# Later gate rows, V evictions ahead of the first sums, a wider routing stretch and a denser expert stream in an attention and expert-layer kernel

**Profile.** How to read it: one execution, slowest core, us unless ns; L and a number is a source line. 1 busy time by engine, 2 the same in 40 slices (tenths; PEclk the granted TensorE clock), 3 DMA queues, 4 the chain that set the end, 5 groups by cost and what they waited for, 6 DMA issues and landing times.

```text
span 1428.6 us, 24923 instructions; the slowest of 8 cores (1411.3 to 1428.6 us)
## 1 busy us (share of the span) xinstructions
PE 1354.7 (95%) x9042; PEld 835.0 (58%) x9042; DVE 772.6 (54%) x1115; ACT 566.5 (40%) x740; POOL 564.8 (40%) x517
## 2 busy tenths in 40 slices
PE   5999589999999999999979999999999999999997
PEld 2455244447666665666646666666666666666653
DVE  4886378875888988889572323232323232322230
ACT  3666023444444444444233434343434343434341
POOL 1012000000445545454245455555464555464564
PEclk9999879999999999999999999999999999999999
DMA  9999954763568987775115776877666868687875
GB/s 224 276 243 215 145 170 152 218 197 123 129 162 148 177 162 163 165 161 142 42 31 164 179 209 170 212 194 205 188 191 182 218 173 207 196 182 193 196 195 142
DMA packets 58903, 251.49 MB, mean 176 GB/s; under 512 B 7616, under 2 KB 8000, under 8 KB 48256
## 3 DMA queue, kind: packets, MB, share of 16 engines
q0 software_dynamic: 28768, 151.27, 48.1%
q1 hardware_dynamic: 25552, 82.38, 18.7%
q10 hardware_dynamic: 4464, 16.25, 3.6%
HBM read 203.22 MB, written 87.29 MB: 203 GB/s over the span
## 4 chain that ended last, share of the span: by engine, by line
PE 74%; DMA 11%; DVE 5%; issue 3%; ACT 2%; DVEq 2%; POOL 2%; ACTq 0%; SPq 0%; POOLq 0%
PE pO L1130 24%; PE pS L1105 23%; PE pE L1147 8%; PE pO L1089 5%; PE pO L1017 4%; DMA s_xnb<-xnb 3%; DMA out<-px 3%; PE pS L1089 2%; DMA We<-s_W,widx 2%; DVE dump L577 2%; PE pS L1017 2%; PE pO L1061 1%; PE pE L1139 1%; ACT stag L967 1%; DVEq L664 1%
## 5 line engine op out<-in xcount | busy, mean ns | idle before, releaser
L1130 PE MATMUL pO<-V,ring 128*128 128x512 bf16 x2040 | 487.2, 382 | 6.1 <-ACT stag L967 5.9
L1105 PE MATMUL pS<-Qb,xnT 128*128 128x256 bf16 x4096 | 488.3, 273 | 3.7 <-DVE run L665 2.6
L1105 PEld LDWEIGHTS pS<-Qb,xnT 128*128 128x128 bf16 x4096 | 399.7, 98 | 99.7 <-issue 7.9
L665 DVE TENSOR_TENSOR run<-run,pS 128x512 f32<-128x512 f32 x240 | 165.0, 688 | 455.9 <-ACT ring L978 433.9
L978 ACT COPY ring<-pS 128x512 f32<-128x512 f32 x256 | 149.7, 585 | 478.1 <-PE pS L1105 459.2
L1130 PEld LDWEIGHTS pO<-V,ring 128*128 128x128 bf16 x2040 | 199.0, 98 | 208.4 <-issue 17.6
L577 DVE SCALAR_TENSOR_TENSOR dump<-px,nmean,G 128x1024 uint8<-128x1024 f32 x192 | 263.7, 1373 | 28.9 <-DMA px<-x 8.4
L447 POOL TENSOR_TENSOR acc<-acc,ring 128x512 f32<-128x512 f32 x112 | 156.1, 1394 | 200.5 <-ACT ring L990 199.5
L450 POOL TENSOR_TENSOR acc<-acc,ring 128x512 f32<-128x512 f32 x112 | 153.1, 1367 | 16.1
L687 DVE TENSOR_TENSOR ring<-ring,pM 128x1024 f32<-128x1024 f32 x128 | 154.6, 1212 | 4.5 <-PE pM L1191 3.2
L1147 PE MATMUL pE<-We,xgT 128*128 128x512 bf16 x624 | 148.1, 380 | 7.6 <-DMA We<-s_W,widx 7.5
(11 more groups left out here) (131 smaller groups left out, 836.8 us busy)
## 6 DMA issues: line engine op xcount, KB each, us to landing
px<-x SPq DMA_DIRECT2D x64, 512.0 KB, 4.5
xin<-x SPq DMA_DIRECT2D x32, 512.0 KB, 7.8
s_W<-ewp POOLq DMA_DIRECT2D x32, 512.0 KB, 9.1
out<-px SPq DMA_DIRECT2D x32, 512.0 KB, 6.1
out<-stag POOLq DMA_DIRECT2D x30, 512.0 KB, 9.7
s_xnb<-xnb SPq DMA_DIRECT2D x32, 256.0 KB, 8.1
s_Q<-Qst ACTq DMA_DIRECT2D x14, 512.0 KB, 5.5
Qb<-s_Q ACTq DMA_DIRECT2D x14, 512.0 KB
```

Source lines behind the costliest of these rows:

```text
L665: v.tensor_tensor(run[:], run[:], ps, op=Alu.max).then_inc(v_max, 1)
L1105: mm = t.matmul(pS[:, o:o + 256], xnT4[:, 2 * k + kt, dc, :], Qb4[:, b % 2, dc, :], start=(dc == 0), stop=(dc == 7))
L1130: mm = t.matmul(pO[q][:, h * 512:(h + 1) * 512], ptile(c, kt, q), V3[:, 2 * k + kt, h * 512:(h + 1) * 512], start=(k + kt == 0), stop=(k = ...
```

**Timings so far.**

| what | value |
|---|---|
| time, median of 3 runs | 1427.07 us (lowest 1426.97) |
| profiled execution: its own time | 1429.98 us |
| its span on the slowest core (core 0) | 1428.6 us |
| PE (TensorE) busy | 1354.7 us, 95% |
| DVE (VectorE) busy | 772.6 us, 54% |
| ACT (ScalarE) busy | 566.5 us, 40% |
| POOL (GpSimd) busy | 564.8 us, 40% |
| share of the chain that ended last | PE 74%, DMA 11%, DVE 5% |
| PE busy from 145 to 175 us | 18.40 us of 30 |
| granted TensorE clock from 175 to 210 us | 0.74 |
| PE busy from 700 to 760 us | 50.02 us of 60 |
| PE busy from 760 to 1380 us | 617.83 us of 620 |

**Reference program.**

```python
xn = _layernorm(x)                                  # x: 8 x 4096 x 1024, f32
Q = xn @ Wq.T + bq;  K = xn @ Wk.T + bk;  V = xn @ Wv.T + bv
attn = softmax(Q @ K.T * D ** -0.5) @ V             # D = 1024, one head
scores = einsum('bsh,eh->bse', x, gate_w)           # 8 experts; _L0_ffn_ref also gets xn
onehot = one_hot(argmax(scores), 8)
ffn = x + einsum('bsef,bse->bsf', einsum('bsh,efh->bsef', x, expert_w), onehot)
out = x + attn + ffn                                # ffn evaluated on xn
```

**Modification.** Four things move. ScalarE issues the three loads of `G2` (with the waits for all of V and all stores of `s_xnb` in front of them) after the 16th of the 64 query blocks and no longer ahead of the first copy of `Mt`. VectorE does the subtraction on `G1` and `pass1(0)` behind all 32 evictions of V, and `stat(4)` behind the first eviction and no longer ahead of it. The pieces of the routing stand at steps R0 + (0, 3, 4, 5, 6, 7, 8, 11) in place of (0, 2, 3, 4, 5, 6, 7, 9); the count matmul moves from R0 + 1 to R0 + 2, the inversion matmuls from R0 + 8 to R0 + 10, the first gathers from R0 + 10 to R0 + 12, and C0 from 104 to 106. An expert tile comes every 27/4 half steps in place of 29/4, so the last one starts at half step 469 in place of 484.

```diff
-C0 = 104
+C0 = 106
 R0 = 90
-ROUTE_AT = {R0 + s: k for k, s in enumerate((0, 2, 3, 4, 5, 6, 7, 9))}
+ROUTE_AT = {R0 + s: k for k, s in enumerate((0, 3, 4, 5, 6, 7, 8, 11))}
...
-    return 2 * C0 + 1 + 29 * n // 4
+    return 2 * C0 + 1 + 27 * n // 4
...
-STAT_AFTER = {2: 5, 3: 6, 4: 7}
+STAT_AFTER = {0: 4, 2: 5, 3: 6, 4: 7}
...
-                if c == R0 + 10:
+                if c == R0 + 12:
                     g.wait_ge(v_perm, 1)
...
-            stat(4)
             v.wait_ge(ld_bv, 16)
...
-                if i == 29:
-                    v.wait_ge(ld_g1, 48)
-                    for k in range(2):
-                        v.tensor_tensor(G1[:, k * D:(k + 1) * D], G1[:, k * D:(k + 1) * D],
-                                        G1[:, 2 * D:3 * D], op=Alu.subtract)
-                if i == 30:
-                    pass1(0)
-
-            for i in range(1, NT):
+            v.wait_ge(ld_g1, 48)
+            for k in range(2):
+                v.tensor_tensor(G1[:, k * D:(k + 1) * D], G1[:, k * D:(k + 1) * D],
+                                G1[:, 2 * D:3 * D], op=Alu.subtract)
+            for i in range(NT):
                 pass1(i)
...
-            a.wait_ge(v_V, NT)
-            for p in range(4):
-                a.wait_ge(st_xnb[p], 16 * 8)
-            for k in range(3):
-                a.dma_start(G2[:, k * D:(k + 1) * D],
-                            gw_h[:, (4 + k) * D:(5 + k) * D]).then_inc(ld_g2, 16)
             for c in range(8):
                 a.wait_ge(t_M, c + 1)
                 a.copy(Mt[:, c * D:(c + 1) * D], pX[c % 3][:]).then_inc(a_M, 1)
...
+                if k == 15:
+
+                    a.wait_ge(v_V, NT)
+                    for p in range(4):
+                        a.wait_ge(st_xnb[p], 16 * 8)
+                    for r in range(3):
+                        a.dma_start(G2[:, r * D:(r + 1) * D],
+                                    gw_h[:, (4 + r) * D:(5 + r) * D]).then_inc(ld_g2, 16)
...
-                if c == R0 + 1:
+                if c == R0 + 2:
                     t.wait_ge(v_oh, 1)
...
-                if c == R0 + 8:
+                if c == R0 + 10:
                     t.wait_ge(v_inv, 2)
```

**Effect.** Run time went down by 1.3%.

The kernel after the change took 1407.15 us (median of 4, 1406.32 to 1414.14), against 1427.07 us for the kernel before in the same series (median of 3). The ratio of the means is 0.987, with a 95% interval of 0.983 to 0.9909: about 20 us, or 1.4%, faster. In some executions cores of one die show a granted clock of 0.81 to 0.97 for the whole run and take longer; the times given here are of the other executions, except that three of the five behind the ratio of the kernel with only the loads of G2 moved have two cores at 0.97. The profiled execution has a span of 1404.9 us on core 5, the slowest.

A forecast was written before the change was run, and what follows sets the result against it. The prediction took TensorE to bound the kernel nearly everywhere, a change being worth the TensorE idle time removed, less what another engine then imposes. Terms 8 + 8 + 4 = 20 us gave 1407 us, range 1396 to 1419 us.

The forecast's parts named there:

- The weight product: At the first copy of Mt: 19.6 us wait and slow matmuls go, about 22 us, of which 8 us gain counted.
- The forecast wait of some 12 us: At the first score maximum: TensorE will wait some 12 us there instead, perhaps with a lowered clock for 2 us.
- The routing: In the routing: three more steps remove the 3.2 us one-hot wait and most of 6.1 us for Ar; 8 us gain.
- The end: At the kernel's end: denser expert stream ends before the product with V; 4 us gained of 7.5 us waits for We.
- The V stage: Ahead of the weight product: earlier V evictions free TensorE, but VectorE's transfer-bound sums set the pace; 0 us.
- The danger named: At the expert tiles: late weight gathers, one tile in four waiting 3.8 us, add 38 us against 20 gained; 1445 us.

**Why the prediction was right.**

The prediction was 1407 us in a range of 1396 to 1419 us; measured were 1407.15 us. The main cause of the gain is that TensorE no longer stands 19.6 us in front of the weight product for ScalarE's first copy of Mt, which stood in ScalarE's program behind a wait for the stores of xnb (one of them took 42.94 us in the chain of waits): with only the three loads of G2 and their waits put back the kernel took 1417.11 us, so half of the 20 us comes from there. The other half comes from the routing and from the experts behind it. In both places less came through than the waits there add up to, and the prediction had counted that. That the sum hit the time within 0.2 us is luck: the parts came out at 7.4, 7.8 and 5.1 us, and read from one execution each they are sure to about 2 us.

**The weight product: 8 us forecast.** The step was that the wait of 19.6 us and its lowered clock go, but only VectorE's idle time, 9.4 us before its first score maximum on the slowest core, can reach the end, less 2 us for the clock. This held. TensorE is busy at full clock from 145 to 175 us. The first maximum came 9.4 us earlier as a mean over the cores, 7.4 us were left sixteen score tiles later, and TensorE waited 19.8 us for that maximum on the slowest core. That both numbers are 9.4 us is chance: VectorE's idle time was 9.8 us as a mean, and on single cores the maximum came 3.3 to 17.3 us earlier. The forecast wait of some 12 us was 14.5 us as a mean; cores 1, 2, 3 and 7 show 11.0 to 12.5 us, and the slowest cores 19.8 and 20.3 us, on which VectorE waited 26.8 and 27.8 us for loads of x rather than 19.5 to 24.2 us. The proof that VectorE leads there is the run with 22 sums left out: the wait fell to 0.9 us and the kernel to 1391.7 and 1395.1 us.

**The routing: 8 us forecast.** The step was that the waits of 3.2 us for the one-hot and 6.1 us for Ar go for the most part when VectorE gets more steps for the same work. They became 0 and 0.5 us, and the stretch was 10.0 us shorter, 7.8 us without work that was only deferred. TensorE's granted clock from 640 to 775 us rose from 0.96 to 1.00 on core 0. VectorE was busy for 90.9 us of these 135 us before and 92.1 us after: its work stayed, and what had been short was the time between its start and the step at which TensorE asked for the result. That VectorE stays the busy engine there, as the prediction has it, is not what the trace shows, for TensorE was busy for 127.1 us.

**The end: 4 us forecast.** The step was that of 7.5 us of waits for the expert weights 4 us are gained, because evictions hidden by them will show. It came out at 5.1 us in the profiled execution, and by the same reckoning at 4.0 and 2.7 us in the two other kernels that have the wide routing and the dense experts. The waits for the weights fell from 6.1 to 0.4 us as a mean over the cores, those for ScalarE's evictions of the product with V behind score tile 128 rose from 0.7 to 1.8 us, and 0.8 us of waits for gathered tokens came up: the discount was right in kind. What I did not see is that this term and the routing cannot be had apart. With the routing widened alone the experts start later, and the stretch behind the routing took 5.9 us more; on five cores the load of `fin` behind the last scatter released the final sum. With the experts made denser alone only 1.3 us came, which is within what this stretch moves by itself. Together that stretch took 2.9 us less than before. So the sum was right, but as a claim on the parts "8 and 4" it was not: the routing alone won 11.0 us in its stretch and lost 5.9 us behind it, 5.1 us in all.

**The V stage: 0 us forecast,** because VectorE's sums set the pace there anyway. The TensorE waits for V's evictions, 3.7 and 1.7 us, fell to 0.6 us on the slowest core, and the first maximum did not move: 318.1 us with the whole change and 317.7 us with the loads of G2 alone, and 327.7 us with all of the change but these loads against 327.5 us before. That these sums are bound by transfers, as the prediction calls them, is only half of it: VectorE does wait 23.2 us for x as a mean, but with fewer sums the first maximum came 14.0 us earlier.

**The danger named,** that closer expert tiles make the gathers late at one tile in four, did not come: 0.9 us of waits for We in all on the slowest core. It was not made of nothing, for with the denser experts alone 2.7 us of such waits came up in the steady part.

**What to carry to other kernels.**

Before a wait of the busiest engine is counted as a gain, look at the next place where it meets another engine and read how long that other one stands idle there. Here 9.8 us of idle time, as a mean over the cores, let 9.4 us of 22 us through; on a single core the number did not hold, because its loads landed at other times in the other execution. A wait at the new place costs the lowered clock again. When a stage is given more steps, look at what is pushed out at the far end: here a wider routing stretch won 11.0 us and gave 5.9 us back until the work behind it was packed closer. And where whole times say little, the times of the same instruction on all cores still tell stages apart, to about 2 us here; how far they move where nothing was changed has to be read from the same runs.

**What the runs showed of the hardware.**

An idle stretch of TensorE cost its clock wherever it was put. 32 matmuls of 512 columns took 9.70 us after 19.6 us idle at the weight product, against 6.91 us at full clock. 32 of 256 columns took 6.32 us after 19.8 us idle at the scores, against 3.65 us in the kernel before, and with 22 sums fewer, where the longest wait was 0.9 us, the clock stayed at 1.00. 8 of 512 columns took 3.34 us after 5.8 us idle for a weight gather, against 1.73 us elsewhere.

The clock fell without any idle time too: during 328 matmuls of one column each, with TensorE busy for all of 175 to 210 us, the granted clock went to 0.50, and the next 32 matmuls of 512 columns took 9.82 us, against 7.07 us for 32 later ones in the same view.

A load of x that VectorE needed landed late when three loads of 512 KB from ScalarE's queue and two stores of Q were issued together ahead of it: waits of 0.9 to 4.1 us on every core at 227 to 233 us, gone when those loads stood about 18 us earlier and the stores where they were. The DMA share from 210 to 280 us was 0.73, so the average over a window didn't tell of this collision; the order of the issues did.
